# Per-relation projections of graph edges: mask every column of a tile, or sort the tile and project a range of columns

## The diff under test

In the branch that these inputs take, `project_edges` gives way to `project_sorted` (the old function stays for inputs whose types are too unevenly spread). Setup computes for each edge its slot in its own tile when the tile is ordered by type, and writes the slots and the ordered types to DRAM. Per tile, a one-hot matmul on each gathered block takes the place of a transpose: it transposes and orders the edges at once. The weights become the stationary operand, and relation r streams only columns LO[r] to HI[r] of the ordered tile, 49, 77, 82, 77 and 49 columns, for q, k and v apart: 15 matmuls. The head sums and the bias become two matmuls that stream 8 columns, v is transposed back, and one more one-hot matmul restores the order of v and logits together. The shifted passes of the softmax and the products of `attended_messages` run on VectorE alone.

```diff
+SPREAD = [5 * (P * (r / R) * (1 - r / R)) ** 0.5 for r in range(R + 1)]
+LO = [max(0, math.floor(P * r / R - SPREAD[r])) for r in range(R)]
+HI = [min(P, math.ceil(P * (r + 1) / R + SPREAD[r + 1])) for r in range(R)]
+AT = [sum(HI[k] - LO[k] for k in range(r)) for r in range(R + 1)]
...
             layer0_nodes(nc, m, from_sums=True)
+            project_edges(nc, m)
         with nc.Else():
             layer0_nodes(nc, m, from_sums=False)
-        project_edges(nc, m)
+            project_sorted(nc, m)
...
+            dve.wait_ge(ranked, 1)
+            nc.vector.tensor_copy(first_of[:, 0:2, :], ps_ends[:])
+            link(nc.vector.tensor_copy(first_of[:, 2:4, :], ps_w[:]))
+            nc.vector.tensor_copy(slot_of[:, 0, :], ps_edge[0][:, 0, :])
+            nc.vector.tensor_tensor(slot_of[:, 1, :], ps_edge[0][:, 1, :], first_of[:, 0, :], ALU.add)
+            nc.vector.tensor_tensor(slot_of[:, 2:4, :], ps_edge[1][:], first_of[:, 1:3, :], ALU.add)
+            link(nc.vector.tensor_tensor(slot_of[:, 4, :], ps_edge[2][:, 0, :], first_of[:, 3, :], ALU.add))
+            link(nc.vector.tensor_tensor(slot_pick, slot_of, type_of, ALU.mult))
+            nc.vector.tensor_reduce(m.slot[:], slot_pick.rearrange("p r t -> p t r"), AX.X, ALU.add).then_inc(slot_ok, 1)
...
+def project_sorted(nc, m):
...
+            def turn(i, j):
...
+                pe.wait_ge(masked, done(t - 2))
+                nc.tensor.matmul(ps_t[u][:, 0, :], rows[:, s, 0, :], into[:, u, :], start=True, stop=True)
+                nc.tensor.matmul(ps_t[u][:, 1, :], rows[:, s, 1, :], into[:, u, :], start=True,
+                                 stop=True).then_inc(turned, 1)
+
+            def project(i, j):
+
+                t, u = i * TURN + j, j % 2
+                pe.wait_ge(masked, done(t))
+                pe.wait_ge(qk_ok, done(t - 2))
+                for k, side in enumerate((1, 0, 0)):
+                    for r in range(R):
+                        last = nc.tensor.matmul(ps_qkv[u][:, k, LO[r]:HI[r]], m.w_qkv[:, r, k, :],
+                                                xt[:, u, side, AT[r]:AT[r + 1]],
+                                                start=(k == 0 and r == 0), stop=(k == 2 and r == R - 1),
+                                                skip_group_check=True)
+                last.then_inc(projected, 1)
+
+            def finish(i, j):
...
+                nc.tensor.transpose(ps_vl[u][:, 0:F], vt[:, u, :], m.ident[:])
+                nc.tensor.matmul(ps_vl[u][:, F:F + H], qk[:, u, :], m.by_head[:], start=True, stop=False)
+                nc.tensor.matmul(ps_vl[u][:, F:F + H], hot_type[:, j // half, j % half, :], m.bias_5[:],
+                                 start=False, stop=True).then_inc(finished, 1)
+
+            def undo(i, j):
...
+                nc.tensor.matmul(ps_out[u][:], back[:, u, :], vl[:, u, :], start=True, stop=True).then_inc(undone, 1)
+
+            def step(i, j, first=False, last=False):
+                if not last or j < TURN:
+                    project(i, j)
+                if not last or j + 3 < TURN:
+                    turn(i, j + 3)
+                if (not first or j >= 1) and (not last or j <= TURN):
+                    finish(*at(i, j - 1))
+                if not first or j >= 2:
+                    undo(*at(i, j - 2))
...
+                wide = HI[r] - LO[r]
+                last = nc.vector.scalar_tensor_tensor(
+                    xt[:, u, :, AT[r]:AT[r + 1]], types[:, h, j % half, None, LO[r]:HI[r]].broadcast_to([P, 2, wide]),
+                    float(r), ps_t[u][:, :, LO[r]:HI[r]], ALU.is_equal, ALU.mult)
...
         shifted_pass(
-            "ss_max", m.logit_d, 3, False,
+            "ss_max", m.logit_d,
...
-            fold=lambda ops, heads, of: ops.tensor_tensor(top[:, heads, :], top[:, heads, :], of, ALU.max))
+            fold=lambda of: nc.vector.tensor_tensor(top[:], top[:], of, ALU.max))
...
-        share = 0.62
...
+        pieces = [(0, 2 * TB), (2 * TB, NT)]
```

More of the change, by code:

```diff
@@ L24 @@
 from contextlib import ExitStack
+import math
 F32 = mybir.dt.float32
@@ L244, in setup, with from_spare @@
                          for k in range(2))
+        taken = [2 * NPROBE * NT + 4 * RING * W]
+        def from_spare(parts, *shape):
+            at, taken[0] = taken[0], taken[0] + math.prod(shape)
+            names = "abcd"[:len(shape)]
+            return spare[0:parts, at:taken[0]].rearrange(
+                f"p ({' '.join(names)}) -> p {' '.join(names)}", **dict(zip(names[1:], shape[1:])))
+        ones_p, earlier = from_spare(P, P), from_spare(P, P)
+        type_of, slot_of, slot_pick = (from_spare(P, R, NT) for _ in range(3))
+        below_r, first_of = (from_spare(P, R - 1, NT) for _ in range(2))
+        typ_rows, sorted_r, slot_rows = (from_spare(HALF, 2, R - 1, P), from_spare(HALF, 2, 2, P),
+                                         from_spare(HALF, 2, P))
         dst_b = sb("dst_b", [P, NT])
@@ L326, in _ @@
             act.dma_start(bias_in[:], m.bias.partition_broadcast(P)).then_inc(weights_in, 16)
+            act.dma_start(m.bias_5[:], m.bias).then_inc(weights_in, 16)
             act.dma_start(m.gam_b[:], m.gamma.partition_broadcast(P)).then_inc(weights_in, 16)
@@ L336, in _ @@
                               allow_slow_non_contiguous=True).then_inc(pads_out, 16)
-            act.wait_ge(weights_in, (4 + 3 * R) * 16)
+            act.wait_ge(weights_in, (5 + 3 * R) * 16)
             act.wait_ge(pads_out, 32)
+            act.wait_ge(sorted_ok, 1)
+            for a in range(2):
+                act.dma_start(m.sorted_d[a * HALF * P:(a + 1) * HALF * P].rearrange("(p c) -> p c", c=P),
+                              sorted_r[:, 1, a, :]).then_inc(sorted_out, 16)
+            act.wait_ge(slots_ok, 1)
+            for a in range(2):
+                act.dma_start(m.slot_d[a * HALF * P:(a + 1) * HALF * P].rearrange("(p c) -> p c", c=P),
+                              slot_rows[:, a, :]).then_inc(sorted_out, 16)
+            act.wait_ge(sorted_out, 64)
         @block.gpsimd
@@ L479, in _ @@
                 nc.vector.tensor_scalar(m.of_type[:, :, r], typ_f[:], float(r), None, ALU.is_equal)
+            for r in range(R):
+                nc.vector.tensor_scalar(type_of[:, r, :], typ_f[:], float(r), None, ALU.is_equal)
+            for r in range(1, R):
+                nc.vector.tensor_scalar(below_r[:, r - 1, :], typ_f[:], float(r), None, ALU.is_lt)
             dve.wait_ge(w_turned, 1)
-            nc.vector.tensor_copy(m.w_nb[:], ps_w[:, 0, :])
-            nc.vector.tensor_copy(m.w_out[:], ps_w[:, 1, :])
@@ L483, in _ @@
-            dve.wait_ge(weights_in, (4 + 3 * R) * 16)
+            nc.vector.tensor_copy(m.w_nb[:], ps_w[:, 0, 0:F])
+            nc.vector.tensor_copy(m.w_out[:], ps_w[:, 1, 0:F]).then_inc(types_ok, 1)
+            for r in range(1, R):
+                last = nc.vector.tensor_scalar(typ_rows[:, :, r - 1, :], typf_r[:], float(r), None, ALU.is_lt)
+            link(last)
+            link(nc.vector.tensor_reduce(starts_r[:], typ_rows, AX.X, ALU.add))
+            for r in range(1, R):
+                for a in range(2):
+                    row = m.local_id[0:HALF, 0:P]
+                    to = sorted_r[:, (r - 1) % 2, a, :]
+                    if r == 1:
+                        last = nc.vector.tensor_scalar(to, row, starts_r[:, a, 0:1], None, ALU.is_ge)
+                    else:
+                        last = nc.vector.scalar_tensor_tensor(to, row, starts_r[:, a, r - 1:r], sorted_r[:, r % 2, a, :],
+                                                              ALU.is_ge, ALU.add)
+                link(last) if r < R - 1 else last.then_inc(sorted_ok, 1)
@@ new lines, in _ @@
+            link(nc.vector.tensor_tensor(slot_pick, slot_of, type_of, ALU.mult))
+            nc.vector.tensor_reduce(m.slot[:], slot_pick.rearrange("p r t -> p t r"), AX.X, ALU.add).then_inc(slot_ok, 1)
+            for r in range(1, R):
+                nc.vector.memset(first_lim[:, 0, r - 1:r], float(LO[r]))
+                nc.vector.memset(first_lim[:, 1, r - 1:r], float(HI[r - 1]))
+            nc.vector.tensor_reduce(first_ext[:, 0, :], first_of[0:1, :, :], AX.X, ALU.min)
+            link(nc.vector.tensor_reduce(first_ext[:, 1, :], first_of[0:1, :, :], AX.X, ALU.max))
@@ L484, in _ @@
+            dve.wait_ge(weights_in, (5 + 3 * R) * 16)
             nc.vector.tensor_scalar(m.bias_r[:], bias_in[:], SCALE, None, ALU.mult)
@@ L538, in _ @@
             pe.wait_ge(w_in, 32)
-            nc.tensor.transpose(ps_w[:, 0, :], w0_r[:], m.ident[:])
+            nc.tensor.transpose(ps_w[:, 0, 0:F], w0_r[:], m.ident[:])
             pe.wait_ge(centre_ok, 1)
-            nc.tensor.matmul(ps_w[:, 1, :], wo_r[:], centre[:], start=True, stop=True).then_inc(w_turned, 1)
+            nc.tensor.matmul(ps_w[:, 1, 0:F], wo_r[:], centre[:], start=True, stop=True).then_inc(w_turned, 1)
             pe.wait_ge(cols_ok, 1)
@@ L554, in _ @@
             last.then_inc(window_ps, 1)
```

(246 more changed lines are left out.)

69 lines of the change are left out of this document (47 added, 22 removed).

## The program it belongs to

```python
for r in range(R):                                  # R = 5 relations, 8 heads of 16
    mask = edge_types == r
    q = jnp.einsum('eh,khd->ekd', x_dst, W_Q[r])
    k = jnp.einsum('eh,khd->ekd', x_src, W_K[r])
    v = jnp.einsum('eh,khd->ekd', x_src, W_V[r])
    logits = (q * k).sum(-1) / scale + attn_bias[r][None, :]
    masked_logits = jnp.where(mask[:, None], logits, NEG)
    max_v = jnp.maximum(jax.ops.segment_max(masked_logits, dst, num_segments=n), NEG)
    exp_l = jnp.where(mask[:, None], jnp.exp(masked_logits - max_v[dst]), 0.0)
    sum_exp = jax.ops.segment_sum(exp_l, dst, num_segments=n)
    attn = exp_l / (sum_exp[dst] + 1e-12)
    out = out + jax.ops.segment_sum(attn[:, :, None] * v, dst, num_segments=n)
```

## Where the time went without the edit

| What | Value |
|---|---|
| time, median of 3 runs | 1795.23 us (1795.18 to 1802.54) |
| the profiled execution | 1808.41 us, span 1806.5 us |
| TensorE matmul busy | 1380.1 us (76%) |
| TensorE weight load busy | 1254.8 us (69%) |
| VectorE busy | 1266.7 us (70%) |
| GpSimd busy | 1047.7 us (58%) |
| ScalarE busy | 698.4 us (39%) |
| 420 to 1160 us (projections): TensorE matmul, weight load, VectorE | 703.61, 643.12, 514.30 of 740 us |
| 1200 to 1360 us (softmax and products): VectorE, GpSimd | 110.69, 72.96 of 160 us |

### Its profile

The page is one execution under the profiler, slowest core; times in us unless marked ns, Lnnn a source line. Parts: engine busy times, 40 slices in busy tenths (PEclk is TensorE's granted clock), DMA queues, the critical chain, the costliest instruction groups (busy, mean ns, idle before and its releaser), DMA issues. The chain is left out here.

```text
span 1806.5 us, 38294 instructions
## 1 busy us (share of the span) xinstructions
PE 1380.1 (76%) x9583; PEld 1254.8 (69%) x9584; DVE 1266.7 (70%) x5668; ACT 698.4 (39%) x2063; POOL 1047.7 (58%) x1054
## 2 busy tenths in 40 slices
PE   1188888896499999999999999910002988888885
PEld 1188888885399999999999999910001777777774
DVE  4377777774377777777777777727685788888886
ACT  0066666663211111111111111100000899999998
POOL 3555555552265555555555555204543889988997
PEclk9999999998699999999999999965555999999998
DMA  4599999999221212221112122050324788898883
GB/s 95 134 262 286 274 279 287 269 283 195 93 68 49 57 58 58 58 58 49 57 58 57 58 58 57 21 112 19 75 60 89 185 234 221 229 230 226 228 228 113
DMA packets 279873, 249.54 MB, mean 138 GB/s; under 512 B 43709, under 2 KB 216521, under 8 KB 279825
## 3 DMA queue, kind: packets, MB, share of 16 engines
q1 hardware_dynamic: 186298, 139.82, 29.7%
q10 hardware_dynamic: 74071, 69.40, 12.7%
q0 software_dynamic: 19456, 39.82, 8.9%
HBM read 164.36 MB, written 84.56 MB: 138 GB/s over the span
## 5 line engine op out<-in xcount | busy, mean ns | idle before, releaser
L1140 DVE SCALAR_TENSOR_TENSOR pe_xt<-pe_typ_b,pe_ps_t 128x256 f32<-128x256 f32 x980 | 388.5, 414 | 185.2 <-PE pe_ps_qkv L1098 185.2
L1098 PE MATMUL pe_ps_qkv<-w_qkv,pe_xt 128*128 128x256 f32 x1960 | 456.9, 380 | 0.0
L1098 PEld LDWEIGHTS pe_ps_qkv<-w_qkv,pe_xt 128*128 128x128 f32 x1960 | 358.5, 191 | 40.8
L1070 POOL DMA_INDIRECT pe_rows<-x_d,pe_idx x196 | 184.7, 943 | 280.2 <-DVE pe_idx L1135 227.8
L1121 ACT COPY pe_q<-pe_ps_qkv 128x128 f32<-128x128 f32 x196 | 52.0, 265 | 624.7 <-PE pe_ps_qkv L1098 624.7
L1095 PE MATMUL pe_ps_qkv<-w_qkv,pe_xt 128*128 128x128 f32 x1960 | 251.9, 276 | 0.0
L829 POOL DMA_INDIRECT n_rows<-in_x,n_idx x196 | 187.6, 957 | 86.2 <-issue 47.7
L1095 PEld LDWEIGHTS pe_ps_qkv<-w_qkv,pe_xt 128*128 128x128 f32 x1960 | 235.5, 193 | 0.1
L1073 POOL DMA_INDIRECT pe_rows<-x_d,pe_idx x196 | 184.8, 943 | 64.8 <-issue 60.5
L1575 PE MATMUL n_ps_t<-n_onehot,n_win 128*128 128x128 f32 x784 | 116.3, 293 | 97.3 <-DVE n_onehot L1710 97.2
L858 PE MATMUL n_ps_t<-ident,n_xg 128*128 128x128 f32 x784 | 111.9, 287 | 96.5 <-DVE n_onehot L728 96.4
(11 more groups left out here) (194 smaller groups left out, 2480.4 us busy)
## 6 DMA issues: line engine op xcount, KB each, us to landing
n_win<-rows_d SPq DMA_DIRECT2D x392, 65.0 KB
n_win<-att_d SPq DMA_DIRECT2D x392, 65.0 KB
n_xg<-in_x ACTq DMA_DIRECT2D x48, 512.0 KB
x_d<-n_yg ACTq DMA_DIRECT2D x48, 512.0 KB
n_xg<-x_d SPq DMA_DIRECT2D x48, 512.0 KB
out_x<-n_yg SPq DMA_DIRECT2D x48, 512.0 KB
rows_d<-n_rows ACTq DMA_DIRECT2D x49, 260.0 KB, 4.8
pe_typ_b<-typ_d SPq DMA_DIRECT2D x28, 448.0 KB
```

Of the source, the lines that this page charges most:

```text
L1070: nc.gpsimd.indirect_dma_start(rows[:, s, 0, :], None, m.x1_d, bass.IndirectOffsetOnAxis(idx[:, s, 0:1], axis=0)).then_inc(src_in[s], 16)
L1098: last = nc.tensor.matmul(ps_qkv[u][:, 1:3, :], xt[:, u, r, 0, :], m.w_qkv[:, r, 1:3, :], start=(r == 0), stop=(r == R - 1))
L1140: last = nc.vector.scalar_tensor_tensor(xt[:, u, r, :, :], typ_b[:, j % TURN, None, :].broadcast_to([P, 2, P]), float(r), ps_t[u][:], ALU. ...
```

## Measured

Run time went up by 58.5%.

The changed kernel takes 2846.06 us (median of 4 runs, 2845.68 to 2848.06) where the kernel before took 1795.2 us in the same comparison: a ratio of 1.5847, 95% interval 1.5808 to 1.5887. The change makes the kernel 58% slower, and 1051 us are to be accounted for.

A forecast was written before the change was run, and what follows sets the result against it. TensorE was taken to set the pace of the projections. The 1795 us before, plus 186 over 196 tiles, less 28 in softmax and products, plus 14 in setup, gave 1967 us; predicted 1970 us, range 1900 to 2045.

The forecast's parts named there:

- A pass past 128 stationary float32 columns costs its weight load, however few columns it streams: Projections: each such pass costs about 0.107 us at full clock, so the 30 passes take 3.2 us, as before.
- the rival that was named: Projections: weight loads hide entirely, short passes cost 0.058 us, a tile about 2.8 us, kernel near 1640 us; chance of faster 0.09.
- the extra 0.05 us: Setup: passes of 98 columns start 0.214 us apart past 128 stationary columns, about 0.16 past one; the difference is the weight load.
- A tile takes 4.45 us in place of 3.50: Projections: 3.2 us of projection passes plus ordering 0.45, transpose 0.11, heads and bias 0.43, restoring 0.23; 186 us over 196 tiles.
- VectorE and ScalarE stayed hidden: Projections: both engines get less work per tile than TensorE's 4.45 us and so add no time.
- At full clock: Projections: the condition under which a pass with 128 stationary float32 columns was priced at about 0.107 us.
- Softmax and products on VectorE alone lose 28 us: Softmax and products: a fold took 3.19 us beside GpSimd, an equal operation alone 1.79; together they lose about 28 us.
- Setup costs 14 us: Setup: the added serial work was allowed 14 us.

## Review

### Why the prediction was wrong

The direction was right and the size far off: 1970 us were predicted (1900 to 2045), 2846 measured. The main cause is TensorE's clock: the prediction took the full clock for granted, and the changed kernel ran its projections at half of it, which cost 823 us of the 1051.

*A pass past 128 stationary float32 columns costs its weight load, however few columns it streams: right.* With TensorE brought to its full clock ahead of the stage by a lead of wide matmuls, 30 projection passes of 49 to 82 columns took 3.28 us, 0.109 us each; 3.2 us were predicted. With all 128 columns streamed they took 3.34 us. The 20 wider passes of the kernel before took 3.28 us as well, so cutting the streamed columns of a tile from 1920 to 1002 brought nothing, and the rival that was named, short passes at the price of their columns and a kernel near 1640 us, did not come about. The prediction had halved 0.214 us, the distance of such passes in setup, on the ground that TensorE ran slowly there. (It is this whole distance, and not the extra 0.05 us that it speaks of, that equals 128 streamed columns at half speed.) The trace gives a granted clock of 1.00 for that stretch of setup, 18 to 22 us, but at 0.50 the same kind of pass took 0.209 us in the changed kernel; the passes bear the prediction out, and the clock recorded in setup does not fit them. The Trainium skill, page "TensorE: Matmul & The Clock Gate", section "LDWEIGHTS (loading the stationary operand)", gives a weight load in ns as its columns over 1.2, which makes an estimate of 107 ns for 128 columns. The full-clock run agrees with 109 ns per pass, while at the lower clock the same passes took 209 ns.

*A tile takes 4.45 us in place of 3.50: the mechanism right, the size too small.* At the full clock it took 4.77 us. The passes around the projection cost 1.49 us, not 1.22: ordering 0.52 for 0.45, heads and bias 0.52 for 0.43, restoring the order 0.34 for 0.23, and the transpose 0.11 as predicted. That makes (4.77 - 3.50) x 196 = 249 us where 186 were predicted. (The prediction's own terms add up to 4.42 us and not 4.45, which is 6 us of the 186.) VectorE and ScalarE stayed hidden, as predicted: 384 and 202 us busy of the 1750.

*"At full clock": the step that failed, and the main cause of the measured time.* The prediction priced each pass at the full clock, the one at which the projections ran before, and put the loss of it at nothing without a reason, although it had read a slower TensorE in setup. The changed kernel ran them at a granted clock of 0.50, 1.2 GHz, from 500 to 2250 us without a rise, and a tile took 8.97 us in place of 4.77. The cost of that is (8.97 - 4.77) x 196 = 823 us of the 1051. Both kernels enter the stage at 0.50, after a pause of TensorE. Before, passes of 128 and 256 columns brought the clock back to 1.00 within the first tiles. After, the passes stream 49 to 82 columns and wait for weight loads, and the clock did not rise. Three runs, each made once, show that the streams ahead of and in the stage settle it. With all 128 columns streamed, passes and weight loads unchanged in number, the clock rose in the first tile and the kernel took 2049.83 us. With the short ranges kept and 40 matmuls of 384 columns put ahead of the first tile, the clock rose during those and stayed at 1.00 over all 932 us of short streams behind them: 2082.5 us. With short matmuls of 66 columns in their place, about as long and as unbroken, it stayed at 0.50: 2897.11 us. At the full clock the sum would have been 1795 + 249 - 29 + 8 = 2023 us, an estimate from these traces that lies inside the predicted range; so the clock alone put the result outside it.

A first explanation, that short streams cannot hold the full clock, fell with the second of these runs. They held it; they did not raise it. Why the streams of 128 columns raised it and those of 49 to 82 did not stays open. The figure that hides the matter is the busy share: TensorE was busy 1750.00 of 1750 us, in both its matmul and, nearly, its weight load (1740.54), at half its speed. The Trainium skill, same page, Part 1, says that "the default state is throttled, and activity releases the throttle". The first half agrees with the entry at 0.50 in both kernels; against the second, the engine was busy by the records for 1750 us here and the throttle was not released.

*Softmax and products on VectorE alone lose 28 us: right.* They lost 29 us. A fold of 1568 elements that took 3194 ns while GpSimd worked beside it took 1786 ns alone, so giving up the helper was faster: by 13.4 us in the pass for the maximum, 8.5 in the pass for the sum and 6.1 in the products.

*Setup costs 14 us: too much.* It cost 8 us. VectorE's chain to the last search for equal keys did grow by about 14 us, but VectorE then waited 0.6 us for GpSimd's reduction over partitions, where it had waited 6.9.

### What to carry to other kernels

Before cutting the columns that a matmul streams, look at what sets the distance of its passes: where the weight load sets it, fewer columns bring nothing (here 0.109 us a pass with 49 to 82 columns and 0.111 with 128), and more, narrower matmuls bring more weight loads. Read the granted clock beside the busy share for every stage, and at its entry, where it can have fallen over a pause, as it did here: a stage of narrow streams may not bring it back. Here 40 wide matmuls ahead of the first tile, 28 us of work, made the kernel some 790 us faster, but they only undid the clock's part; the sorted form stayed slower than the form that masks every column.

### What the runs showed that was not expected

TensorE's clock kept the level that it entered a stage of short streams with, either of them: 1.00 for 932 us after wide matmuls, 0.50 for 1750 us without them, with the same instructions in the same order behind the entry. More work took less time: the run that streamed 128 columns in place of 49 to 82 was some 820 us faster, each measured against its own run of the kernel before.

A float32 pass with 128 stationary columns took 0.109 us at the full clock and 0.209 us at the lower, for 49 to 82 streamed columns, and 64 matmuls of 66 columns ran at 0.213 us a pass (27.2 us for 128). So the weight load, which sets the distance of these passes, slows down with the clock.
